# Attention and whitening on one core: the end of the stream rebuilt, with idle products between Newton's steps

## The chip, the core and the metric

The kernel runs on one core of a Trainium2 chip. The metric is the device time of one execution in microseconds (us), as the median of the runs; the profile is one further execution. TensorE is called PE in the rows (PEld is its weight loads), VectorE DVE, ScalarE ACT, GpSimd POOL, SyncE SP.

## The reference

`x` is (16, 64, 64, 256): 16 images of 4096 positions and 256 channels. Layer 0 is an attention block, layer 1 a whitening over all 65536 positions.

```python
theta = x @ w_theta                        # 4096 x 32 for each image
phi   = maxpool2x2(x @ w_phi)              # 1024 x 32
attn  = softmax(theta @ phi.T)             # 4096 x 1024
g     = maxpool2x2(x @ w_g)                # 1024 x 128
y     = sigma * ((attn @ g) @ w_out) + x

f     = y.reshape(n, 256).T - mean         # n = 65536
ff    = (1 - EPS) * (f @ f.T / (n - 1)) + EPS * eye(256)
L     = cholesky(ff, lower=True)
out   = (solve_triangular(L, eye(256), lower=True) @ f).T * gamma + beta
```

## The kernel before

**Stream.** `stream` takes the 128 tiles of 512 positions. For each tile TensorE makes scores, transposed scores, the attention product into `ps_oy` and the output projection `project_out`, all ordered by hand with semaphores. VectorE's `residual` adds `x` and leaves `y_val`; SyncE stores it to `yN` in device memory (`y_spill`) and GpSimd adds it to `y_sum` by an accumulating transfer. `y` is split into a rounded part and a remainder (`y_split`), and `moments_of` multiplies them, every second tile, into `ps_scores`; VectorE adds that to `moment`. For the last tile the code behind the loop rounds `o` (`round_o`), makes its remainder (`split_o`), projects, adds the residual in two halves, and splits `y` (`split_y`, `split_y_lo`).

**Between stream and whitening.** Each stage is a `Block`, and all engines meet in a barrier between two of them. After the stream the semaphores are cleared. A small block multiplies the moments of the last two tiles and adds them. `covariance` sums the columns of `y_sum` on TensorE, builds three 128x128 blocks of the covariance matrix on VectorE, and on SyncE issues 16 loads of `yN` into the room of `theta` and `y_split` (`y_slots`), for the whitening. `newton` finds the inverse Cholesky factor of each diagonal block by four Newton turns. Every step counts up one semaphore:

```python
after(base)
pe.matmul(ps_st[:, 0, 0:P], a, wT, start=True, stop=True).then_inc(s_f, 1)
after(base + 2)
pe.matmul(ps_st[:, 1, 0:P], wT, product, start=True, stop=True).then_inc(s_f, 1)
after(base + 4)
pe.matmul(ps_oy[:, 0, 0:P], step_T, w, start=True, stop=True)
pe.matmul(ps_oy[:, 1, 0:P], w, step_T, start=True, stop=True).then_inc(s_f, 1)
```

VectorE copies the first product to `product`, masks the second into `step_T`, and updates `w` and `wT` from the last two. Between the halves the coupling block and the second diagonal block (`schur`) are made. At the end one word, `settled_rows`, says whether both halves have settled; all engines load it, and only if they haven't is `eliminate` run (in the profiled execution it isn't).

**Whitening.** `fold` brings gamma and the mean into the factor, and `whiten` transposes and multiplies all 128 tiles, with tile `n + 16` loaded as soon as tile `n` is transposed.

Of the kernel before, what the change touches and what calls it, by code (L numbers as in the profile page):

```python
# [11 lines left out]
P = 128  # L12
NT = 512
# [6 lines left out]
def attention_whitening_kernel(nc, xT, xN, w_theta, w_phi, w_g, w_out, sigma, gamma, beta, outT):  # L20
# [53 lines left out]
    with ExitStack() as ctx:  # L74
# [208 lines left out]
        def moments_of(pe, acc, slot, first):  # L283


            for j in range(NC):
# [21 lines left out]
        def stream(img, opening=False, closing=False):  # L308
# [40 lines left out]
            def out_bank(t, half):  # L349

                return (t + half) % 2 if t == tiles - 1 else t % 2
# [5 lines left out]
            with nc.Block() as block:  # L357
                @block.sync
                def _(sp):
# [65 lines left out]
                    for half in range(2):  # L425
# [3 lines left out]
                                     y_val[:, last % 3, rows_of, :]).then_inc(s_yst[last % 3], 16)  # L429
                    for k in range(3):  # L430
# [6 lines left out]
                def _(pe):  # L437
# [126 lines left out]
                    def project_out(t, half):  # L564

                        if half == 0:
                            pe.wait_ge(s_olo, t + 1)
                        elif t < tiles - 1:
                            pe.wait_ge(s_y, 2 * t + 1)
                        else:  # L570
                            pe.wait_ge(s_y, 2 * t)
# [30 lines left out]
                    project_out(tiles - 1, 0)  # L602
                    project_out(tiles - 1, 1)

                @block.scalar
                def _(act):
# [70 lines left out]
                    for q in range(last_q):  # L677
# [21 lines left out]
                        if k is not None and k + 2 < loads:  # L699
                            split_x(k + 2)  # L700

                @block.vector
                def _(dve):
# [76 lines left out]
                    def round_o(t):  # L780
                        dve.wait_ge(s_av, MB * (t + 1))
                        dve.wait_ge(s_yps, 2 * (t - 1))
                        dve.tensor_copy(o_hi[:, t % 2, :], ps_oy[:, t % 2, :]).then_inc(s_ohi, 1)

# [32 lines left out]

                    def split_y_lo(t):
                        dve.wait_ge(s_yhi, t + 1)
                        dve.wait_ge(s_ylo, t)  # L820
                        dve.tensor_tensor(y_split[:, t % Y_RING, :, C:], y_val[:, t % 3, :, :],
                                          y_split[:, t % Y_RING, :, 0:C].bitcast(F32), ALU.subtract
                                          ).then_inc(s_ylo, 1)
# [55 lines left out]
                    round_o(tiles - 1)  # L879
                    split_o(tiles - 1)  # L880
                    residual(tiles - 1, 0)
                    residual(tiles - 1, 1)
                    split_y(tiles - 1)
                    split_y_lo(tiles - 1)

                @block.gpsimd
                def _(pool):
# [59 lines left out]
        stream(0, opening=True)  # L947
        stream(0, closing=True)


        s_rest = sem("s_rest")
        with nc.Block() as block:
            @block.tensor
            def _(pe):
                moments_of(pe, ps_scores[:, 0, :], Y_RING - 2, True)
                moments_of(pe, ps_scores[:, 0, :], Y_RING - 1, False).then_inc(s_rest, 1)

            @block.vector
            def _(dve):
                dve.wait_ge(s_rest, 1)  # L960
                dve.tensor_tensor(moments_flat, ps_scores[:, 0, 0:NT + UPPER], moments_flat,
                                  ALU.add).then_inc(s_rest, 1)

# [5 lines left out]
        hl = scratch[:, 0:3, :]  # L969
# [15 lines left out]
        off = more[:, 5, :]  # L985
        rinv = sb("rinv", [P, 1])
# [14 lines left out]
        for room in (theta[:, :, :].rearrange("p u n -> p (u n)"),  # L1001
# [24 lines left out]


def covariance(nc, s_f, y_sum, row_s, mean, hl, a_mat, moment, ident, ones, ps_scores, ps_st, ps_oy, total,
               y_slots, landed, yN):


    C = row_s.shape[1]
    CC = C // P
    with nc.Block() as block:
        @block.sync
        def _(sp):
            for k, slot in enumerate(y_slots):
                sp.dma_start(slot, yN[k]).then_inc(landed[k], 16)

        @block.tensor  # L1040
        def _(pe):
            for j in range(NC):
                last = pe.matmul(ps_oy[0:1, 0, 0:C], ones[:, 0:1], y_sum[:, j, :], start=(j == 0), stop=(j == NC - 1))
            last.then_inc(s_f, 1)
            for a in range(CC):
                for j in range(NC):
                    last = pe.matmul(ps_oy[:, 1, a:a + 1], y_sum[:, j, a * P:(a + 1) * P], ones[:, 0:1],
                                     start=(j == 0), stop=(j == NC - 1))
# [459 lines left out]
```

## Time and profile before

| | us |
|---|---|
| median of 3 runs (lowest, highest) | 2620.99 (2618.73, 2622.05) |
| the profiled execution | 2618.81 |
| its span, first to last instruction | 2617.1 |
| stream, to the last attention product | 2145.54 |
| from there to the first whitening product | 84.4 |

The mean granted clock of TensorE over the span is 0.979 of 2.4 GHz. TensorE is counted busy for 2509.4 us (96%), VectorE for 75%, ScalarE for 65% and GpSimd for 52%. A plain-f32 product stands in the profile as two records (x2), so a count of 8 there is four products. Line numbers (L1116) are those of the kernel before.

### The profile page before, as it was taken

How to read it: one execution, taken by the hardware profiler on the slowest of the kernel's cores; microseconds unless marked ns; L12 is line 12 of the kernel's file. 1: busy time of each engine (PE TensorE's matmuls, PEld its weight loads, DVE VectorE, ACT ScalarE, POOL GpSimd, SP SyncE). 2: the span in 40 equal slices, each digit the busy share in tenths (PEclk: the TensorE clock that was granted, in tenths of full speed). 3: DMA queues.
4: the chain of work that ended last, by engine and by line, in shares of the span. 5: the costliest groups of instructions: out<-in, count | busy, mean ns of one | idle time of the engine just before them, and what ended most of it. 6: DMA issues, size and time to landing. Idle time of an engine off the chain costs nothing. (4 is left out here: it accounts for less than half of the span.)

```text
span 2617.1 us, 36721 instructions
## 1 busy us (share of the span) xinstructions
PE 2509.4 (96%) x11139; PEld 1887.7 (72%) x11139; DVE 1965.7 (75%) x2634; ACT 1708.7 (65%) x2963; POOL 1369.2 (52%) x1160
## 2 busy tenths in 40 slices
PE   5999999999999999999999999999999985999998
PEld 3677777777777777777777777777777763888887
DVE  7678787878787878787878787878787753566665
ACT  4676767676767676767676767677766740555555
POOL 3465666666666666666666666666665550111111
PEclk8999999999999999999999999999999995999999
DMA  2444444454545454545454545454544443899995
GB/s 88 122 130 130 130 127 134 123 138 118 143 115 144 112 144 115 145 113 145 115 140 118 142 117 143 115 143 117 142 119 107 120 121 129 291 356 354 356 356 212
DMA packets 192459, 407.48 MB, mean 156 GB/s; under 512 B 89376, under 2 KB 93856, under 8 KB 192288
## 3 DMA queue, kind: packets, MB, share of 16 engines
q1 hardware_dynamic: 155424, 271.20, 32.8%
q0 software_dynamic: 36864, 134.23, 20.1%
q8 instruction: 79, 1.29, 0.2%
q14 instruction: 92, 0.75, 0.1%
HBM read 201.66 MB, written 134.22 MB: 128 GB/s over the span
## 5 line engine op out<-in xcount | busy, mean ns | idle before, releaser
L643 ACT ACTIVATE e_val<-ps_st 128x512 f32<-128x512 f32 x1024 | 594.3, 596 | 368.1 <-PE ps_st L532 366.7
L635 ACT ACTIVATE dump<-ps_scores,neg_max 128x1024 bf16<-128x1024 f32 x512 | 570.1, 1113 | 249.9 <-DVE neg_max L756 247.3
L756 DVE TENSOR_REDUCE neg_max<-ps_scores 128x1 fp32r<-128x1024 f32 x512 | 624.5, 1220 | 107.6 <-PE ps_scores L495 105.4
L908 POOL TENSOR_TENSOR e_lo<-e_val,e_hi 128x512 fp32r<-128x512 f32 x256 | 330.1, 1290 | 394.8 <-ACT e_hi L652 239.9
L561 PE MATMUL ps_oy<-e_val,g_val 128*128 128x512 f32 x1024 | 524.2, 593 | 0.0
L532 PE MATMUL ps_st<-theta,phi 97*128 97x512 f32 x1024 | 470.6, 460 | 7.6 <-PEq L944 3.7
L495 PE MATMUL ps_scores<-phi,theta 96*128 96x512 f32 x1024 | 390.4, 463 | 17.8 <-DVE g_pool L724 11.6
L903 POOL CAST e_hi<-e_val 128x512 fp32r<-128x512 f32 x384 | 263.7, 687 | 255.5 <-ACT e_val L643 145.5
L890 POOL TENSOR_TENSOR x_lo<-x_raw,x_hi 128x1024 fp32r<-128x1024 f32 x126 | 314.1, 2493 | 85.2 <-ACT x_hi L610 85.2
L920 POOL TENSOR_TENSOR y_split<-y_val,y_split 128x1024 fp32r<-128x1024 f32 x127 | 310.8, 2447 | 90.1 <-DVE y_split L816 90.1
L495 PEld LDWEIGHTS ps_scores<-phi,theta 96*128 96x128 f32 x1024 | 190.5, 192 | 160.6 <-issue 122.7
L532 PEld LDWEIGHTS ps_st<-theta,phi 97*128 97x128 f32 x1024 | 192.8, 188 | 106.3 <-issue 35.5
L1458 DVE TENSOR_TENSOR x_lo<-ps_scores,x_hi 128x1024 fp32r<-128x1024 f32 x128 | 156.8, 1225 | 138.0 <-ACT x_hi L1434 138.0
L777 DVE TENSOR_TENSOR e_lo<-e_val,e_hi 128x512 fp32r<-128x512 f32 x256 | 244.2, 954 | 18.5 <-POOL e_hi L903 17.1
L808 DVE SCALAR_TENSOR_TENSOR y_val<-ps_oy,recip,x_nat 128x256 f32<-128x256 f32 x512 | 221.3, 474 | 40.7 <-PE ps_oy L577 37.4
L289 PE MATMUL ps_scores<-y_split 128*128 128x512 f32 x520 | 222.0, 427 | 21.0 <-issue 13.0
L561 PEld LDWEIGHTS ps_oy<-e_val,g_val 128*128 128x128 f32 x1024 | 186.2, 191 | 32.0 <-issue 0.5
L551 PE MATMUL ps_oy<-e_hi,g_hi 128*128 128x512 f32 x512 | 203.5, 397 | 0.0
L552 PE MATMUL ps_oy<-e_hi,g_lo 128*128 128x512 f32 x512 | 202.2, 395 | 0.0
L557 PE MATMUL ps_oy<-e_lo,g_hi 128*128 128x512 f32 x512 | 202.2, 395 | 0.0
L290 PE MATMUL ps_scores<-y_split 128*128 128x384 f32 x520 | 176.7, 340 | 0.0
L1434 ACT CAST x_hi<-ps_scores 128x1024 fp32r<-128x1024 f32 x128 | 130.0, 1015 | 53.4 <-PE ps_scores L1398 50.4
(175 smaller groups left out, 4761.1 us busy)
## 6 DMA issues: line engine op xcount, KB each, us to landing
x_raw<-in_xT SPq DMA_DIRECT2D x128, 512.0 KB, 5.6
x_nat<-in_xN SPq DMA_DIRECT2D x128, 512.0 KB, 5.1
y_sum<-y_val POOLq DMA_DIRECT2D x128, 512.0 KB, 5.5
y_spill<-y_val SPq DMA_DIRECT2D x127, 512.0 KB, 3.4
theta<-y_spill SPq DMA_DIRECT2D x64, 512.0 KB, 6.4
y_split<-y_spill SPq DMA_DIRECT2D x64, 512.0 KB, 6.4
out<-y_val POOLq DMA_DIRECT2D x64, 512.0 KB, 6.1
out<-x_nat POOLq DMA_DIRECT2D x64, 512.0 KB, 6.0
```

The source lines that it names most:

```text
L289: pe.matmul(acc[:, 0:NT], y2[:, 0:P], y2, **flags)
L495: last = pe.matmul(acc[:, h * NT:(h + 1) * NT], theta[0:SHIFT, image % 2, c_in * P:(c_in + 1) * P], phi[0:SHIFT, image % 2, h * NT:(h + 1) ...
L532: pe.matmul(ps_st[:, q % 2, :], phi[0:SHIFT + 1, u, b * P:(b + 1) * P], theta[0:SHIFT + 1, u, place * NT:(place + 1) * NT], start=True, st ...
L561: pe.matmul(acc, g_val[:, u, b, :], e_val[:, q % RING, :], start=first, stop=last).then_inc(s_av, 1)
L635: act.activation(dump[:, k % 2, :], half_of("chunk", k), ACT.Exp, bias=neg_max[:, t % TURNS, j:j + 1].bitcast(F32), accum_out=total[:, t % ...
L643: act.activation(e_val[:, q % RING, :], ps_st[:, q % 2, :], ACT.Exp).then_inc(s_e, 1)
L756: dve.tensor_reduce(neg_max[:, t % TURNS, j:j + 1], half_of("chunk", k), AX.X, ALU.max, negate=True).then_inc(s_max, 1)
L777: dve.tensor_tensor(e_lo[:, slot, :], e_val[:, q % RING, :], e_hi[:, slot, :].bitcast(F32), ALU.subtract).then_inc(s_elo_dve, 1)
L890: pool.tensor_tensor(x_lo[:, k % 2, :, :], x_raw[:, k % 2, :, :], x_hi[:, k % 2, :, :].bitcast(F32), ALU.subtract).then_inc(s_xlo, 1)
L903: pool.tensor_copy(e_hi[:, splits(q) % SPLIT_RING, :], e_val[:, q % RING, :]).then_inc(s_ehi, 1)
L908: pool.tensor_tensor(e_lo[:, splits(q) % SPLIT_RING, :], e_val[:, q % RING, :], e_hi[:, splits(q) % SPLIT_RING, :].bitcast(F32), ALU.subtr ...
L920: pool.tensor_tensor(y_split[:, t % Y_RING, :, C:], y_val[:, t % 3, :, :], y_split[:, t % Y_RING, :, 0:C].bitcast(F32), ALU.subtract).then ...
```

## The change

The last tile goes by halves: `o` is rounded and projected by halves of 256 columns, ScalarE rounds `y` by halves, VectorE makes the remainders, and the moments of the last two tiles are multiplied inside the stream's block (`moments_of` gets a `half`). There is no clearing of semaphores and no barrier behind the stream, and no blocks of their own for moments, covariance and Newton: `summary_tensor`, `summary_vector`, `summary_scalar` and `summary_sync` are called at the end of the stream's block, with a semaphore for each kind of step. The matrix blocks are accumulated on TensorE, from the moments times `-TOTAL` on the diagonal and the outer product of the column sums. The last tile's columns are summed from `y_val`, not through `y_sum`. In a Newton turn `wT` comes before `w`. The test of the off-diagonals comes later in VectorE's order. `keep_busy` issues products of two weight tiles into a part of `ps_scores` that nothing reads.

```diff
@@ stream: sync, tensor, scalar, vector
+                    summary_sync(sp, last_q)
...
-                    project_out(tiles - 1, 0)
-                    project_out(tiles - 1, 1)
+                    last = tiles - 1
+                    acc, room = (ps_scores[:, (len(items) + k) % 2, :] for k in range(2))
+                    pe.transpose(ps_st[:, 1, 0:P], below[:, :], ident[:, :]).then_inc(p_below, 1)
+                    project_out(last, 0)
+                    project_out(last, 1)
...
+                    moments_of(pe, acc, (last - 1) % Y_RING, True)
+                    for half in range(2):
+                        pe.wait_ge(f_ylo, half + 1)
+                        done = moments_of(pe, acc, last % Y_RING, False, half)
+                    done.then_inc(f_mom, 1)
+                    pe.wait_ge(s_ysum, 16 * last)
+                    for j in range(NC):
+                        pe.matmul(ps_st[0:1, 0, 0:C], ones[:, 0:1], y_sum[:, j, :], start=(j == 0), stop=False)
+                    for j in range(NC):
+                        sums = pe.matmul(ps_st[0:1, 0, 0:C], ones[:, 0:1], y_val[:, last % 3, j, :], start=False,
+                                         stop=(j == NC - 1))
+                    sums.then_inc(f_sum, 1)
+                    summary_tensor(pe, acc, room)
...
+                    for half in range(2):
+                        act.wait_ge(s_y, 2 * last + half + 1)
+                        act.copy(y_split[:, last % Y_RING, 2 * half:2 * half + 2, 0:C],
+                                 y_val[:, last % 3, 2 * half:2 * half + 2, :]).then_inc(f_yhi, 1)
+                    summary_scalar(act)
...
-                    sum_y(tiles - 1)
-                    pool.wait_ge(s_ysum, 16 * tiles)
-
-            nc.all_engine_barrier(sems_to_clear=range(cleared[0].num, cleared[-1].num + 1))
+                    pool.wait_ge(s_ysum, 16 * (tiles - 1))
+
+            if opening:
+                nc.all_engine_barrier(sems_to_clear=range(cleared[0].num, cleared[-1].num + 1))
...
+        def summary_tensor(pe, acc, room):
+
+            def keep_busy(count):
+                for _ in range(count):
+                    pe.matmul(acc[:, NT:NT + P], w_g_hi[:, 0, :], w_g_lo[:, 0, :], start=True, stop=True)
...
+                pe.matmul(bank[k], minus_total, flat[:, hh:hh + P], start=True, stop=False)
+                pe.matmul(bank[k], minus_total, flat[:, hl:hl + P], start=False, stop=False)
+                pe.matmul(bank[k], flat[:, lh:lh + P], minus_total, start=False, stop=False)
+                if k == 0:
+                    pe.wait_ge(f_row, 1)
...
+            keep_busy(4)
...
+                for i in range(NEWTON_STEPS):
+                    turn, state = NEWTON_STEPS * half + i + 1, (NEWTON_STEPS + 1) * half + i + 1
+                    pe.wait_ge(f_wT, state)
+                    pe.matmul(ps_st[:, 0, 0:P], a, wT, start=True, stop=True).then_inc(p_product, 1)
+                    keep_busy(4)
+                    pe.wait_ge(f_product, turn)
+                    pe.matmul(ps_st[:, 1, 0:P], wT, product, start=True, stop=True).then_inc(p_error, 1)
+                    keep_busy(4)
+                    pe.wait_ge(f_step, turn)
+                    pe.wait_ge(f_w, state)
+                    pe.matmul(ps_oy[:, 1, 0:P], w, step_T, start=True, stop=True).then_inc(p_wT, 1)
+                    pe.matmul(ps_oy[:, 0, 0:P], step_T, w, start=True, stop=True).then_inc(p_w, 1)
+                    keep_busy(2)
+                pe.wait_ge(f_wT, (NEWTON_STEPS + 1) * (half + 1))
+                if half == 0:
+                    pe.wait_ge(f_a, 3)
+                    pe.matmul(bank[0], wT, a_mat[:, 1, :], start=True, stop=True).then_inc(p_b, 1)
+                    keep_busy(4)
...
+                    pe.matmul(bank[2], b_mat[:, :], w, start=True, stop=True).then_inc(p_x, 1)
+                    keep_busy(16)
...
+        def summary_sync(sp, last_q):
+
+            sp.wait_ge(s_st, last_q)
+            for k, slot in enumerate(y_slots):
+                if k == len(y_slots) - Y_RING * 2:
+                    sp.wait_ge(f_mom, 1)
+                sp.wait_ge(s_yst[k % 3], 16 * (k // 3 + 1))
+                sp.dma_start(slot, yN[k]).then_inc(landed[k], 16)
...
-        covariance(nc, sem("s_cov"), y_sum, row_s, mean, hl, a_mat, moment, ident, ones,
-                   ps_scores, ps_st, ps_oy, TOTAL, y_slots, landed, yN)
-        newton(nc, sem("s_newton"), a_mat, schur, above, below, ident, ones, product, step_T, off,
-               dcol, settled, settled_rows, w_inv, w_invT, b_mat, x_mat, w_10, ps_scores, ps_st, ps_oy)
-
-
-        nc.all_engine_barrier()
```

TensorE behind the last attention product, before (the two `L577` and the branches close the stream's block, `s_cov` is the covariance's semaphore):

```order
L577 MATMUL ps_oy<-w_o_hi,o_lo 128x256
L357 UNCONDITIONAL_BRANCH
L953 UNCONDITIONAL_BRANCH [waits barrier_Pool_Activation_PE_DVE_SP_release]
L289 MATMUL ps_scores<-y_split 128x512
L290 MATMUL ps_scores<-y_split 128x384
...
L952 UNCONDITIONAL_BRANCH
L1040 UNCONDITIONAL_BRANCH [waits barrier_Pool_Activation_PE_DVE_SP_release]
L1043 MATMUL ps_oy<-y_sum,ones 1x256 x4
L1047 MATMUL ps_oy<-ones,y_sum 128x1 x8
L1052 MATMUL ps_st<-row_s 128x256 [waits s_cov]
```

The same place now, from the last projection on (`x_raw` holds the diagonal of `-TOTAL`):

```order
L579 MATMUL ps_oy<-w_o_hi,o_lo 128x256
L289 MATMUL ps_scores<-y_split 128x512 [waits s_yhi,s_ylo,s_momadd,s_z]
L290 MATMUL ps_scores<-y_split 128x384
...
L289 MATMUL ps_scores<-y_split 128x512 [waits f_ylo]
...
L620 MATMUL ps_st<-y_sum,ones 1x256 [waits s_ysum]
L620 MATMUL ps_st<-y_sum,ones 1x256 x3
L622 MATMUL ps_st<-y_val,ones 1x256 x4
L1068 MATMUL ps_scores<-moment,x_raw 128x128 [waits f_eps,f_moment]
L1069 MATMUL ps_scores<-moment,x_raw 128x128
L1070 MATMUL ps_scores<-x_raw,moment 128x128
L1074 MATMUL ps_scores<-row_s 128x128 [waits f_row]
```

The barriers are gone from TensorE's order, half of the sums reads `y_val`, and the products that make the matrix stand where the products of one column stood.

A Newton turn on TensorE now (`x_raw` holds `product` and `step_T`, `e_val` holds `w` and `wT`):

```order
L1087 MATMUL ps_st<-e_val 128x128 [waits f_wT]
L1059 MATMUL ps_scores<-w_g_lo,w_g_hi 128x128 x4
L1090 MATMUL ps_st<-x_raw,e_val 128x128 [waits f_product]
L1059 MATMUL ps_scores<-w_g_lo,w_g_hi 128x128 x4
L1094 MATMUL ps_oy<-x_raw,e_val 128x128 [waits f_w,f_step]
L1095 MATMUL ps_oy<-e_val,x_raw 128x128
L1059 MATMUL ps_scores<-w_g_lo,w_g_hi 128x128 x2
```

Ten products of the weight tiles stand among the four of a turn, each group behind a product whose result VectorE takes.

## Rows read from the trace of the kernel before

**Rows 1.** By stretch: length; busy (instructions) of PE, PEld, DVE, ACT, POOL; clock, DMA share, GB/s.

```profile
2145.54:2156.73 11.19, 1.69 (x13) 1.48 (x13) 4.96 (x8) 0.00 (x0) 2.66 (x2) 0.76 0.66 154
2156.73:2163.89 7.16, 5.73 (x16) 4.76 (x16) 1.09 (x1) 0.00 (x0) 0.00 (x0) 0.66 0.00 0
2163.89:2176.84 12.95, 6.56 (x31) 3.96 (x31) 5.36 (x22) 0.00 (x0) 0.00 (x0) 0.68 0.93 353
2176.84:2220.41 43.57, 25.91 (x75) 17.66 (x75) 14.18 (x56) 1.69 (x3) 0.00 (x0) 0.50 0.22 88
2220.41:2229.93 9.52, 2.34 (x9) 1.86 (x10) 2.33 (x8) 0.00 (x0) 0.00 (x0) 0.50 0.02 5
2229.93:2233.34 3.41, 3.38 (x16) 3.27 (x16) 0.36 (x1) 1.01 (x1) 0.00 (x0) 0.50 0.13 19
...
2240.00:2600.00 360.00, 360.00 (x2079) 307.41 (x2078) 230.15 (x245) 208.00 (x245) 64.84 (x122) 1.00 0.95 338
```

**Rows 2.** Order of time, last tile: start, duration, engine, line, operation [idle before, releaser].

```profile
2145.58 0.69 DVE L783 CAST o_hi<-ps_oy 128x512 fp32r<-128x512 f32 x1 [1.07 <-PE ps_oy L557]
...
2147.05 0.39 PE L575 MATMUL ps_oy<-w_o_hi,o_hi 128*128 128x256 f32 x1 [1.51 <-DVE o_lo L787]
...
2148.16 1.66 DVE L808 SCALAR_TENSOR_TENSOR y_val<-ps_oy,recip,x_nat 128x256 f32<-128x256 f32 x4 [1.16 <-PE ps_oy L577]
...
2150.11 0.87 POOL L916 DMA_DIRECT2D y_sum<-y_val  x1 [2.79 <-DVE y_val L808]
...
2150.58 1.22 DVE L821 TENSOR_TENSOR y_split<-y_val,y_split 128x1024 fp32r<-128x1024 f32 x1
...
2156.76 0.77 PE L289 MATMUL ps_scores<-y_split 128*128 128x512 f32 x1 [8.03 <-PEq L944]
```

**Rows 3.** Order of time, moments and covariance.

```profile
2162.53 1.09 DVE L961 TENSOR_TENSOR moment<-ps_scores,moment 128x896 f32<-128x896 f32 x1 [10.72 <-PE ps_scores L290]
...
2163.94 1.89 PE L1043 MATMUL ps_oy<-y_sum,ones 128*1 128x256 f32 x8 [1.45 <-PEq L952]
...
2165.76 1.95 PE L1047 MATMUL ps_oy<-ones,y_sum 128*128 128x1 f32 x16
...
2167.74 0.41 DVE L1063 COPY row_s<-ps_oy 1x256 f32<-1x256 f32 x1 [4.12 <-PE ps_oy L1047]
```

**Rows 4.** Order of time, the first Newton turn and the next one's first product.

```profile
2179.18 0.80 PE L1116 MATMUL ps_st<-e_val 128*128 128x128 f32 x2 [1.85 <-DVE e_val L1163]
...
2180.02 0.29 DVE L1168 COPY x_raw<-ps_st 128x128 f32<-128x128 f32 x1 [0.89 <-PE ps_st L1116]
...
2183.34 0.80 PE L1116 MATMUL ps_st<-e_val 128*128 128x128 f32 x2 [0.58 <-DVE e_val L1175]
```

**Rows 5.** Order of time, between and behind the Newton halves.

```profile
2195.49 0.28 DVE L1175 SCALAR_TENSOR_TENSOR e_val<-e_val,ps_oy 128x128 f32<-128x128 f32 x1
...
2201.44 0.80 PE L1116 MATMUL ps_st<-e_val,x_raw 128*128 128x128 f32 x2 [2.18 <-DVE e_val L1163]
...
2220.28 0.13 DVE L1202 CAST settled_rows<-ps_scores 1x1 int32<-1x1 f32 x1
...
2224.63 0.29 DVE L1320 TENSOR_SCALAR e_val<-e_val,gam 128x128 f32<-128x128 f32 x1 [4.21 <-issue]
```

**Rows 6.** Order of time, plain-f32 products at the full clock: stream, whitening.

```profile
2143.12 1.02 PE L561 MATMUL ps_oy<-e_val,g_val 128*128 128x512 f32 x2
...
2242.32 1.03 PE L1398 MATMUL ps_scores<-ident,theta 128*128 128x128 f32 x8
```

**Rows 7.** Order of time, the first eight loads on SyncE's queue.

```profile
2163.89 5.40 SPq L1038 DMA_DIRECT2D theta<-y_spill  x8
```

**Rows 8.** Busy time by stretch, three single microseconds.

```profile
2146.00:2147.00 1.00, 0.00 (x0) 0.00 (x0) 0.96 (x2) 0.00 (x0) 1.00 (x1) 1.00 1.02 197
2151.00:2152.00 1.00, 0.00 (x0) 0.00 (x0) 0.81 (x1) 0.00 (x0) 0.00 (x0) 0.71 0.99 260
2168.00:2169.00 1.00, 0.73 (x2) 0.64 (x3) 0.22 (x2) 0.00 (x0) 0.00 (x0) 0.74 0.88 315
```

More of the change, by code:

```diff
@@ L281, in split_before, with moments_of @@
             return earlier[-n] if len(earlier) >= n else None
-        def moments_of(pe, acc, slot, first):
-            for j in range(NC):
+        def moments_of(pe, acc, slot, first, half=None):
+            for j in range(NC) if half is None else (2 * half, 2 * half + 1):
                 y2 = y_split[:, slot, j, :]
@@ L349, in out_bank @@
             def out_bank(t, half):
-                return (t + half) % 2 if t == tiles - 1 else t % 2
+                return (t + 1 - half) % 2 if t == tiles - 1 else t % 2
             def which(k):
@@ L878, in _ @@
                             split_g_lo(k)
[L879 to L884, printed above, removed]
+                    last = tiles - 1
+                    dve.wait_ge(s_av, MB * tiles)
+                    dve.wait_ge(s_yps, 2 * (last - 1))
+                    for half in range(2):
+                        cols = slice(half * C, (half + 1) * C)
+                        dve.tensor_copy(o_hi[:, last % 2, cols], ps_oy[:, last % 2, cols]).then_inc(f_ohi, 1)
+                        dve.wait_ge(f_ohi, half + 1)
+                        dve.tensor_tensor(o_lo[:, last % 2, cols], ps_oy[:, last % 2, cols],
+                                          o_hi[:, last % 2, cols].bitcast(F32), ALU.subtract).then_inc(f_olo, 1)
+                    dve.tensor_scalar(eps_ident, ident[:, :], WHITEN_EPS, None, ALU.mult).then_inc(f_eps, 1)
+                    dve.tensor_scalar(minus_total, ident[:, :], -float(TOTAL), None, ALU.mult).then_inc(f_eps, 1)
+                    residual(last, 0)
+                    residual(last, 1)
+                    for half in range(2):
+                        rows_of = slice(2 * half, 2 * half + 2)
+                        dve.wait_ge(f_yhi, half + 1)
+                        dve.tensor_tensor(y_split[:, last % Y_RING, rows_of, C:], y_val[:, last % 3, rows_of, :],
+                                          y_split[:, last % Y_RING, rows_of, 0:C].bitcast(F32), ALU.subtract
+                                          ).then_inc(f_ylo, 1)
+                    moments_done = sum(kind == "moments" for _step, kind, _k in items)
+                    dve.wait_ge(s_momadd, moments_done)
+                    summary_vector(dve, *(ps_scores[:, (len(items) + k) % 2, :] for k in range(2)))
                 @block.gpsimd
@@ L985, in attention_whitening_kernel @@
         off = more[:, 5, :]
+        eps_ident = more[:, 2, :]
+        minus_total = more[:, 6, :]
         rinv = sb("rinv", [P, 1])
@@ new lines, in attention_whitening_kernel @@
+        f_yhi = sem("f_yhi")
+        f_ylo = sem("f_ylo")
+        f_mom = sem("f_mom")
+        f_sum = sem("f_sum")
+        f_moment = sem("f_moment")
+        f_row = sem("f_row")
+        f_eps = sem("f_eps")
+        f_a = sem("f_a")
+        f_diag = sem("f_diag")
+        f_root = sem("f_root")
+        f_wT = sem("f_wT")
+        f_w = sem("f_w")
+        f_product = sem("f_product")
+        f_step = sem("f_step")
+        f_b = sem("f_b")
+        f_x = sem("f_x")
+        f_off = sem("f_off")
@@ new lines, in summary_scalar @@
+        def summary_scalar(act):
+            act.wait_ge(f_sum, 1)
+            act.copy(row_s[0:1, :], ps_st[0:1, 0, 0:C]).then_inc(f_row, 1)
+            for half in range(2):
+                act.wait_ge(f_diag, 3 * half + 3)
+                act.activation(dcol[:, 2:3], dcol[:, 1:2], ACT.Sqrt).then_inc(f_root, 1)
+        def summary_sync(sp, last_q):
[5 more added lines that the diff above has]
+                sp.dma_start(slot, yN[k]).then_inc(landed[k], 16)
@@ L1016, in attention_whitening_kernel @@
+        stream(0, opening=True)
+        stream(0, closing=True)
         rows = nc.values_load(settled_rows[0:1, 0:1], min_val=0, max_val=P,
```

311 lines of the change are left out of this document (124 added, 187 removed).

## The prediction

> **What bounds the kernel now.** I read the busy table by stretch first. From 2240 us on the whitening keeps TensorE full (360.00 us busy of 360.00) [rows 1]; it is left as it is, and so is the stream up to its last tile, whose products end at 2145.54 us. Between that and the first whitening product at 2229.93 us lie 84.4 us in which TensorE is busy for about half the time, and no other engine, nor the DMA, is full throughout [rows 1]. So that part is a chain, and its length is what can be won. The rows in order of time show its links. First the last tile: copy and remainder of `ps_oy`, output projection, residual, split, and a moment product that starts at 2156.76 us, 4.96 us after the split ended [rows 2]. Then the covariance, from the adding of the moments at 2162.53 us [rows 3] to Newton's first product at 2179.18 us [rows 4]. Then eight Newton turns, 4.16 us from one first product to the next [rows 4], and what lies between and behind the two halves [rows 5]. The granted clock comes last: 0.50, which is 1.2 GHz, from 2176.84 us to 2233.34 us, with TensorE counted busy for 25.91 of Newton's 43.57 us [rows 1].
>
> **The change part by part.** All times are of the profiled execution (2618.81 us; its span is 1.7 us shorter). The median of the runs is 2620.99 us, 2.2 us above it. A difference under 0.2% (5.2 us) is about what a measurement of this kernel can't tell from none.
>
> *Prices at 2.4 GHz.* A plain-f32 pass of 128 columns takes 3.38/16 = 0.21 us at 1.2 GHz [rows 1] and, eight in 1.03 us, about 0.11 us at 2.4 GHz [rows 6]. A Newton product is two passes and takes 0.80 us [rows 4], so 0.38 us of it is not streaming. At 2.4 GHz two passes of 512 columns take 1.02 us, of which 8 x 0.107 = 0.86 is streaming and 0.16 is not [rows 6]; but their weights were loaded ahead. A Newton product at 2.4 GHz thus takes between 0.21 + 0.16 = 0.37 and 0.21 + 0.38 = 0.59 us; I take 0.48, the middle, since its weights can't be loaded ahead and its tail is that of the other row. The Trainium skill, "TensorE: Matmul & The Clock Gate", section "Single matmul latency", gives (219 + N) cycles at 1.2 GHz and (398 + N) at 2.4 GHz, so that the part besides streaming hardly shrinks; for N = 512 that would save 0.23 us for a product where I take 0.32, an estimate by which the sum would be about 2 us less. The trace can't decide it, as no Newton product ran at 2.4 GHz; its 0.80 us is above the page's 0.61 for 1.2 GHz.
>
> *Last tile.* The round and remainder of `o` go by halves of 256 columns, about 0.41 us each (four ops of that width took 1.66 us, against 0.69 for 512) [rows 2]. The first half is done at 2146.5, its six projections (0.7 us) at 2147.35, beside the second half. VectorE then does two 128x128 scalings (0.3 us) ahead of the residual, which ends at 2149.3 instead of 2149.82. ScalarE rounds each half of `y` (0.65, as half of VectorE's 1.22 [rows 2]), the first while VectorE is still in the residual, and VectorE's second remainder ends at 2150.7. TensorE has meanwhile run the moments of the tile before and of the first half, and needs 0.95 us more: 2151.65 against 2162.5. Gone are the barrier, the clearing of semaphores, the wait for the last `y_sum` transfer issued at 2150.11 [rows 2], and 16 moment products at 1.2 GHz: **10.8 us**.
>
> *To Newton's first product.* VectorE's adding (1.09 us, now in two pieces) is hidden by the column sums on TensorE: 16 passes of 256 columns, 8 of which took 1.89 us [rows 3], so 3.8 us, to 2155.4. Four products give the first block of the matrix, the row copy (0.41 [rows 3]) hidden beside three of them: 2156.45. VectorE's scaling, diagonal, sum, reciprocal, ScalarE's root and the first `wT` take 1.8 us, to 2158.25; TensorE is through the other two blocks, the mean and four products of `keep_busy` (dummies, below) at 2158.6. So 6.95 us where 16.65 lay: **9.7 us**. The 20 small VectorE operations and a barrier are gone from the chain.
>
> *Newton.* A turn is now three links, since `wT` is made before `w` and `w` lies beside the next product: product 0.48, VectorE 0.29, two hand-overs of 0.04 to 0.05 (2180.02 - 2179.18 - 0.80 [rows 4]), so 0.87 a link, 2.6 us a turn. Eight turns: 8 x (4.16 - 2.6) = **12.5 us**. The dummies are costed at nothing: four of them at 0.11 us, the row of a 128-column pass, are 0.43 us, under the 0.56 us in which TensorE waits for its own tail and for VectorE. At 0.21 us each (were this type as slow as two of those passes) they would hold the next product up: 5.3 us over the turns, 1.2 elsewhere.
>
> *Between and behind.* From the last update of the first half to the next first product lay 5.95 us [rows 5]; the test of the off-diagonals moves behind the product that it held up, and I count 4.5: **1.4 us**. After the second half 0.4 us in the same way. One of two barriers goes ahead of the load of the settled rows (2220.28 to 2224.63 [rows 5]): 0.3 us, as the gap of 0.27 us between the end of the moments and the first load [rows 3, 7].
>
> *Transfers.* The 16 loads for the whitening are issued from 2149.4, eight of them behind the last stores, eight behind the moments. Eight issues took 5.40 us [rows 7]; 16 x 0.52 MB at the 353 GB/s of the covariance stretch [rows 1] are 24 us, which puts the last at 2174, some 20 us before the whitening. They cost nothing, and nothing is won by them. SP's wait for the moments holds only these loads. GpSimd's last transfer is left out; four sums read `y_val` instead (0.9 us, counted above).
>
> Sum: 10.8 + 9.7 + 12.5 + 1.4 + 0.4 + 0.3 = 35.1 us. That is 2583.7 us for the profiled execution and **2586 us** for the median.
>
> **Whether the clock stays up.** The clock held through TensorE's gap of 1.51 us at 2145.54 to 2147.05 [rows 2, 8], fell soon after 2151, when TensorE had done nothing since the projections of 2148, and fell again soon after 2168, behind 1.95 us of products of one column [rows 2, 3, 8]. At 1.2 GHz Newton's products never brought it back [rows 1]. In the new Newton turn the real products stream 0.85 of 2.6 us and ten dummies 0.5 or more, and no gap reaches 0.5 us; the state it starts from is the full clock of the moments and sums. That is nearer to the stretch that held than to those that fell, so I forecast that it holds.
>
> **The rivals.**
> (1) The dummies don't hold the clock: it falls at the column sums (their products also have one column of output) or in the first turns, and doesn't return. For it: Newton itself at 59% busy stayed low [rows 1]. A turn is then 3 x 1.18 = 3.54 us, from the starts of rows 4, and wins 5.0 instead of 12.5; 0.8 is lost between the halves and up to 1.5 before Newton. Gain 26 us: 2595 us. The same page, section "A second HAM failure mode: psum-queue depth-cycling", says that short idles between groups of products can make the clock swing; here such idles are under 0.5 us, and no row before shows a fall after one so short.
> (2) The clock holds, but dummies of 0.21 us stand ahead of the products: 6.5 us less, 2592 us. Against it: eight passes of the same width at 0.11.
> (3) Slower: the clock is low and the dummies are long. At d us each a turn grows by 2(4d - 0.58) + (2d - 0.16), with the 20 between the halves in all by 100d - 13.8 us. That eats the gain of 26 from d = 0.40 us on; at 0.45 the time is 2624 us. Against it: it takes twice the longest row, 0.21.
> (4) Little of the chain was really waiting: a new wait, such as the loads filling the DMA under a fetch of instructions, costs 12 us or more. Newton's first turns ran under the loads at the same 4.16 us [rows 4, 7], which speaks against it: about 2598 us.
>
> **How the numbers follow.** The forecast 0.62, with a range of its own of 2581 to 2591 (product 0.37 to 0.59: 24 x 0.11 = 2.6 us each way, and the same again for the other links). Rival 1 0.19, rival 2 0.11, rival 4 0.05, rival 3 and other ways to no gain 0.03. The range that holds 8 in 10 runs from 2580 (short products) to 2598 (rival 1 with its losses). All but the last group are faster by far more than 0.2%: faster 0.96, same 0.02, slower 0.02.
>
> **What would show it.** Right: the first moment product of the last tile before 2150, f32 sums of 3.8 us, Newton's first product near 2158.6, 2.6 us from turn to turn at clock 1.00, first whitening product near 2195. Wrong: clock 0.50 in Newton with turns of 3.5 us (rival 1), TensorE without idle ahead of each product (rivals 2, 3), or DMA as the last releaser of an engine there (rival 4). If the new order of sums left the test of the off-diagonals unmet, the elimination that is skipped now would run, 256 pivots one after another, and nothing here would hold.

## The result, and the profile after

The changed kernel takes 2587.64 us (median of 4 runs, 2584.92 to 2589.86) against 2621.52 us of the kernel before beside it (2618.73 to 2623.20): a ratio of 0.9871, with a 95% interval of 0.9854 to 0.9888, or 33.9 us. The forecast was 2586 us, in a range of 2580 to 2598. The profiled execution took 2587.64 us, with a span of 2586.0 us.

The stretches of the changed kernel, to be held against [rows 1] (columns as there). They run from the last attention product's end to the first moment product, to the end of the moment products, to Newton's first product, to the product of the settled test, to the whitening, to where the clock rose in it; the last is in the whitening:

```profile
2146.59:2149.18 2.59, 1.72 (x15) 1.59 (x13) 2.42 (x8) 0.00 (x0) 1.79 (x1) 1.00 1.03 223
2149.18:2152.95 3.77, 3.70 (x19) 2.72 (x18) 2.50 (x5) 1.24 (x2) 0.00 (x0) 1.00 0.77 230
2152.95:2161.10 8.15, 8.15 (x49) 5.25 (x49) 3.07 (x10) 1.85 (x3) 0.00 (x0) 1.00 1.01 394
2161.10:2187.57 26.47, 24.86 (x176) 21.25 (x175) 12.94 (x51) 0.20 (x1) 0.00 (x0) 1.00 0.47 188
2187.57:2197.01 9.44, 2.35 (x11) 1.89 (x10) 2.46 (x8) 0.00 (x0) 0.00 (x0) 0.53 0.02 5
2197.01:2205.18 8.17, 7.52 (x25) 6.27 (x26) 2.45 (x2) 2.02 (x2) 0.00 (x0) 0.50 0.42 128
2210.00:2570.00 360.00, 360.00 (x2077) 307.30 (x2076) 229.76 (x245) 208.01 (x245) 65.25 (x123) 1.00 0.94 337
```

The clock is 1.00 all through Newton. From Newton's first product to the writing of the settled word are 26.5 us where they were 41.1 (the 43.57 of [rows 1] begins 2.34 us ahead of that product). The clock falls behind Newton, and the whitening starts with 8.17 us at 1.2 GHz, where there were 3.41. In the loads' time the DMA is full (1.01; 0.93 before).

The chain from the last attention product to Newton's first product (start, duration, engine, line, operation, and the idle time before with its releaser):

```profile
2146.20 0.39 PE L558 MATMUL ps_oy<-e_lo,g_hi 128*128 128x512 f32 x1
...
2147.57 0.39 PE L577 MATMUL ps_oy<-w_o_hi,o_hi 128*128 128x256 f32 x1 [0.87 <-DVE o_lo L903]
...
2152.61 0.34 PE L290 MATMUL ps_scores<-y_split 128*128 128x384 f32 x1
2152.88 1.89 PE L620 MATMUL ps_st<-y_sum,ones 128*1 128x256 f32 x8
2153.06 0.69 DVE L1119 TENSOR_TENSOR moment<-ps_scores,moment 128x512 f32<-128x512 f32 x1 [1.34 <-PE ps_scores L290]
...
2154.61 1.89 PE L622 MATMUL ps_st<-y_val,ones 128*1 128x256 f32 x8
2156.43 0.49 PE L1068 MATMUL ps_scores<-moment,x_raw 128*128 128x128 f32 x2
...
2157.70 0.49 PE L1068 MATMUL ps_scores<-moment,x_raw 128*128 128x128 f32 x2
...
2159.29 0.29 DVE L1137 TENSOR_SCALAR e_val<-ident,dcol 128x128 f32<-128x128 f32 x1 [0.27 <-ACT dcol L1195]
...
2160.60 0.66 PE L1059 MATMUL ps_scores<-w_g_lo,w_g_hi 128*128 128x128 f32 x4
2161.10 0.43 PE L1087 MATMUL ps_st<-e_val 128*128 128x128 f32 x2
```

From 2149.18 us on TensorE hardly waits: moments, column sums, three blocks of four products (1.27 us a block), the mean, four dummies, Newton. `wT` (L1137) stood ready at 2159.58, 1.5 us before Newton's first product took it: here TensorE's own queue came last.

A Newton turn in the first half:

```profile
2166.28 0.49 PE L1087 MATMUL ps_st<-e_val 128*128 128x128 f32 x2
2166.52 0.64 PE L1059 MATMUL ps_scores<-w_g_lo,w_g_hi 128*128 128x128 f32 x4
2166.80 0.29 DVE L1145 COPY x_raw<-ps_st 128x128 f32<-128x128 f32 x1 [0.36 <-PE ps_st L1087]
2167.15 0.49 PE L1090 MATMUL ps_st<-x_raw,e_val 128*128 128x128 f32 x2
...
2168.02 0.49 PE L1094 MATMUL ps_oy<-x_raw,e_val 128*128 128x128 f32 x2
...
2168.89 0.49 PE L1087 MATMUL ps_st<-e_val 128*128 128x128 f32 x2
```

The link is 0.87 us (2166.28, 2167.15, 2168.02) and the turn 2.61 us, against 4.16 [rows 4]. The product is 0.49 us, against 0.80. No idle time stands at the products, since the four dummies fill it exactly; that the products wait for VectorE and not for them, this page alone can't say (the fourth and ninth experiments do).

Between and behind the halves:

```profile
2171.39 0.29 DVE L1161 SCALAR_TENSOR_TENSOR e_val<-e_val,ps_oy 128x128 f32<-128x128 f32 x1
...
2172.85 1.98 PE L1059 MATMUL ps_scores<-w_g_lo,w_g_hi 128*128 128x128 f32 x16
...
2175.59 0.49 PE L1087 MATMUL ps_st<-e_val,x_raw 128*128 128x128 f32 x2 [0.76 <-DVE e_val L1137]
...
2185.92 0.29 DVE L1161 SCALAR_TENSOR_TENSOR e_val<-e_val,ps_oy 128x128 f32<-128x128 f32 x1
...
2187.61 0.15 DVE L1187 CAST settled_rows<-ps_scores 1x1 int32<-1x1 f32 x1 [0.28 <-PE ps_scores L1111]
2191.77 0.28 DVE L1332 TENSOR_SCALAR e_val<-e_val,gam 128x128 f32<-128x128 f32 x1 [4.02 <-issue]
```

By these rows and those of before, with the places counted alike (in us; before, the last update of the second half started at 16.31 us from its first product, as in the first half [rows 4, 5]):

| stretch | before | after | won | forecast |
|---|---|---|---|---|
| last attention product's end to the adding of the moments | 16.99 | 6.47 | 10.5 | 10.8 |
| to Newton's first product | 16.65 | 8.04 | 8.6 | 9.7 |
| two halves, to the last update, and between them | 38.57 | 24.82 | 13.8 | 12.5 + 1.4 |
| behind, to the whitening's first product | 12.21 | 11.09 | 1.1 | 0.4 + 0.3 |
| sum | 84.42 | 50.42 | 34.0 | 35.1 |

The span is 31.1 us shorter. The other 2.9 us lie outside: the stream, whose code up to here is the same, ended 1.05 us later in this execution (2146.59 against 2145.54), and the whitening took 1.8 us more (388.99 against 387.14 us). That goes with its start at the low clock in every trace with the same whitening: 387.1 to 387.2 us where the start spends 2.7 to 3.8 us at 1.2 GHz (before, 1, 5, 6), 388.9 to 389.6 us where it spends 8.0 to 9.5 (after, 3, 4, 8, 9, 10, 12).

### The profile page after: what moved, and what is told of

It reads as the page before. It is cut to its first block and busy times, and to the rows that moved or that the text cites. A ratio compares the mean times of both kernels' runs of the same rounds, so it can differ in the third digit from the quotient of the medians.

```text
span 2586.0 us, 36924 instructions
## 1 busy us (share of the span) xinstructions
PE 2509.3 (97%) x11256; PEld 1891.9 (73%) x11256; DVE 1963.2 (76%) x2621; ACT 1710.3 (66%) x2966; POOL 1367.8 (53%) x1159
```

## The experiments

Each kernel is given as an edit of the changed kernel, unless it says otherwise. The kernel before beside them took 2619.4 to 2620.4 us.

**1. No dummies.**

```diff
-                for _ in range(count):
+                for _ in range(0):
```

> The changed kernel without any of its dummies; everything else as in it. Theory A, on which the forecast rests (the dummies hold the clock; rival 1 of the prediction is what happens without them): the granted clock falls to 0.50 by the first Newton turns, a product takes 0.80 us instead of 0.49, a turn 3.54 us instead of 2.62, and between the halves three products cost 0.31 us more each: 8 x 0.92 + 0.9 = 8.3 us, so about 2596 us. Theory B (the rebuilt end alone keeps TensorE dense enough, the dummies do nothing): clock 1.00 in Newton, turn 2.62 us, 2588 us.

2593.59 us (2592.88 to 2595.65), ratio 0.9904 (0.9888 to 0.9921). The products of the first turn and the first ones of the next two, and the clock in Newton:

```profile
2160.56 0.49 PE L1087 MATMUL ps_st<-e_val 128*128 128x128 f32 x2
2161.43 0.49 PE L1090 MATMUL ps_st<-x_raw,e_val 128*128 128x128 f32 x2 [0.38 <-DVE x_raw L1145]
2162.30 0.54 PE L1094 MATMUL ps_oy<-x_raw,e_val 128*128 128x128 f32 x2 [0.38 <-DVE x_raw L1155]
...
2163.22 0.79 PE L1087 MATMUL ps_st<-e_val 128*128 128x128 f32 x2
...
2166.75 0.79 PE L1087 MATMUL ps_st<-e_val 128*128 128x128 f32 x2
```

```profile
2160.56:2162.00 1.44, 0.98 (x5) 0.59 (x4) 0.60 (x4) 0.00 (x0) 0.00 (x0) 1.00 1.04 407
2162.00:2163.00 1.00, 0.70 (x4) 0.67 (x4) 0.37 (x2) 0.00 (x0) 0.00 (x0) 0.81 1.03 410
2163.00:2194.60 31.60, 22.59 (x68) 15.53 (x66) 12.55 (x47) 0.20 (x1) 0.00 (x0) 0.50 0.35 140
```

Theory A holds: the clock falls in the first turn, behind two idle times of 0.38 us, and the turns after it take 3.53 us. Without dummies the gain is 26.5 us against the kernel before beside it, so of the 33.9 us some 26 to 28 belong to the rebuilt order, and 6 to 7 to the dummies. No experiment takes the rebuilt order apart; its shares are read from the rows of the table. The loss of the dummies was 2.4 us less dear than expected, since the first turn still ran at the full clock (2.66 us), and since the whitening then spent 2.99 us at 1.2 GHz and not 8.17.

**2. The dummies alone, in the kernel before.**

```diff
@@ newton of the kernel before
                     pe.matmul(ps_st[:, 0, 0:P], a, wT, start=True, stop=True).then_inc(s_f, 1)
+                    keep_busy(4)
...
                     pe.matmul(ps_oy[:, 1, 0:P], w, step_T, start=True, stop=True).then_inc(s_f, 1)
+                    keep_busy(2)
```

(And 4 behind the second product, 4 and 16 between the halves.)

> The kernel before with the dummies alone: 4, 4 and 2 behind the products of a Newton turn, 4 and 16 between the halves, into a bank that nothing reads; the old order of everything else. Newton begins here at a low clock. Theory A (dummies can also raise the clock): it rises in Newton; at 1.00 the first two links of a turn are 0.31 us shorter each and the pair of products 0.55 us, so 4.16 becomes 2.99 us, and eight turns with the products between the halves give up to 10.3 us: 2611 us, somewhat more if the first turns still run low. Theory B (dummies only hold a clock that is already high): clock 0.50 through Newton, turn 4.16 us or slightly more, as four dummies at 0.21 us and the 0.38 us of a product pass 1.18 us by 0.04: 2621 to 2623 us.

2622.66 us (2619.86 to 2624.43), ratio 1.0010 (1.0000 to 1.0019). Newton with all around it, and first products:

```profile
2178.50:2220.00 41.50, 37.13 (x165) 35.83 (x166) 12.13 (x48) 0.89 (x3) 0.00 (x0) 0.50 0.21 83
```

```profile
2180.03 0.80 PE L1121 MATMUL ps_st<-e_val 128*128 128x128 f32 x2 [1.85 <-DVE e_val L1173]
...
2184.39 0.80 PE L1121 MATMUL ps_st<-e_val 128*128 128x128 f32 x2 [0.26 <-DVE e_val L1185]
```

Theory B: the clock stayed at 0.50, and the turn grew from 4.16 to 4.36 us, as the dummies at 1.2 GHz (0.22 us each) stood in the way. In the old order, where Newton begins at 1.2 GHz, the dummies gain nothing; in the rebuilt one, where it begins at the full clock, they are worth 6 to 7 us.

**3, 4. Twice and half the dummies in a turn.**

```diff
-                    keep_busy(4)
+                    keep_busy(8)
...
-                    keep_busy(2)
+                    keep_busy(4)
```

```diff
-                    keep_busy(4)
+                    keep_busy(2)
...
-                    keep_busy(2)
+                    keep_busy(1)
```

> The changed kernel with 8, 8 and 4 dummies in a Newton turn instead of 4, 4 and 2. Theory A (a dummy costs 0.11 us of TensorE's queue, hidden up to the next product's turn): a link cannot be shorter than 0.22 + 8 x 0.112 = 1.12 us where it was 0.87, the third link stays hidden (0.33 + 4 x 0.112 = 0.78): a turn of 3.1 us, 8 x 0.5 = 4 us more, 2591.6 us. Theory B (the link is set by VectorE whatever TensorE does in between): turn 2.62 us, 2588 us. At 0.21 us a dummy the turn would be 4.2 us and the time 2600 us.

> The changed kernel with 2, 2 and 1 dummies in a Newton turn; the 4 ahead of Newton and the 4 and 16 between the halves stay. Theory A1 (half of them is enough to hold the clock): clock 1.00, turn 2.62 us, 2588 us. Theory A2 (it is not): the clock falls to 0.50 in the first half of Newton, perhaps rises behind the 16 dummies between the halves, and the time is 2592 (four turns at 3.54 us) to 2596 us (all eight). Theory B (dummies do nothing at all): 2588 us too, but then without any dummies as well.

Twice: 2588.85, 2591.93, 2601.86 and 2603.40 us, with mean clocks of 0.992, 0.991, 0.986 and 0.986. Half: 2593.48 us at a mean clock of 0.988 in the profiled execution, and 2593.70, 2595.77 and 2597.01 us at 0.984 in the others (median 2594.73). The profiled executions, first that with twice as many:

```profile
2160.80 0.43 PE L1087 MATMUL ps_st<-e_val 128*128 128x128 f32 x2
2163.93 0.44 PE L1087 MATMUL ps_st<-e_val 128*128 128x128 f32 x2
...
2177.33 0.49 PE L1087 MATMUL ps_st<-e_val,x_raw 128*128 128x128 f32 x2 [0.76 <-DVE e_val L1137]
2182.36 0.73 PE L1087 MATMUL ps_st<-e_val,x_raw 128*128 128x128 f32 x2
2188.33 0.73 PE L1087 MATMUL ps_st<-e_val,x_raw 128*128 128x128 f32 x2
```

```profile
2178.28 0.49 PE L1087 MATMUL ps_st<-e_val,x_raw 128*128 128x128 f32 x2 [0.76 <-DVE e_val L1137]
2179.15 0.49 PE L1090 MATMUL ps_st<-x_raw,e_val 128*128 128x128 f32 x2 [0.21 <-DVE x_raw L1145]
```

At the full clock the eight dummies make the turn 3.13 us, as expected, 0.5 more than with four. A dummy takes 0.11 us: sixteen take 1.98 us and four 0.66 in the changed kernel's rows above. With two a link still takes 0.87 us, with 0.21 us idle ahead of the product and VectorE as its releaser. So four dummies do not hold the products up; that price was right. What was not expected: in both of these executions the clock held through the first half and fell 1 to 3 us into the second. With twice the dummies that is dear: 5.97 us a turn. The other three executions with half the dummies are another case. A mean clock of 0.984 is some 83 us at 1.2 GHz in the whole execution (twice 1 - 0.984, times 2594 us), where the profiled one's 0.988 is 62; by this estimate the clock fell some 20 us earlier in them, in the first half already, and their times are those without dummies (2592.88 to 2595.65). So here half the dummies did not hold it: theory A2, in three of four executions.

**5. The third block later.**

```diff
-            for k, (row, hh, hl, lh) in enumerate(blocks):
+            for k in range(2):
...
                     pe.matmul(ps_st[:, 0, 0:P], a, wT, start=True, stop=True).then_inc(p_product, 1)
-                    keep_busy(4)
+                    if turn == 1:
+                        block_part(2, 0)
+                    else:
+                        keep_busy(4)
```

(The same behind the second product; the mean behind the third; VectorE's parts at the turn's end.)

> The changed kernel, with the third block of the matrix and the mean moved behind Newton's first three products, in place of their dummies. Theory A (TensorE's own queue, not VectorE, set the first Newton product in the changed kernel: wT stood ready at 2159.6 us, and the product started at 2161.10 us behind 12 products and four dummies): it now starts 1.4 to 1.5 us earlier, counted from the last product of the column sums, and the time is 2586.2 us. Theory B (the product waits for wT): no change, 2588 us. In both VectorE's two operations on the third block and the mean stand in the first turn and may make it up to 0.3 us longer.

2587.56 us (2585.56 to 2588.43), beside 2588.02 of the unaltered kernel (8, below).

```profile
2155.22 1.89 PE L622 MATMUL ps_st<-y_val,ones 128*1 128x256 f32 x8
...
2160.25 0.49 PE L1087 MATMUL ps_st<-e_val 128*128 128x128 f32 x2 [0.58 <-DVE e_val L1149]
...
2163.35 0.49 PE L1087 MATMUL ps_st<-e_val 128*128 128x128 f32 x2
```

From the second half of the sums to Newton's first product 5.03 us, against 6.49: theory A, 1.46 us, and VectorE is the releaser now. The first turn is 0.5 us longer (3.10 against 2.56), where 0.3 was expected. The 0.9 us that remain are less than the runs' spread.

**6, 7, 11. Products up to the whitening, and an early tile.**

```diff
+                    for _ in range(4):
+                        pe.matmul(acc[:, NT:2 * NT], ident[:, :], flat[:, 0:NT], start=True, stop=True)
...
@@ fold
+            keep_busy(4)
             pe.wait_ge(s_f, 3)
...
+            keep_busy(10)
             pe.wait_ge(s_f, 7)
```

(Six more ahead of the settled test and four at the fold's end.) Kernel 7 is this with the edit of 5, 22 dummies between the halves, and the first tile's transposes in place of the ten:

```diff
-            keep_busy(10)
+            pe.wait_ge(landed[0], 16)
...
+                    last = pe.transpose(turned[:, a, j * P:(j + 1) * P], y_slots[0][:, j, a * P:(a + 1) * P], ident[:, :])
+            last.then_inc(s_turn, 1)
```

Kernel 11 is 7 without the four long products and the six ahead of them.

> The changed kernel with more products that nothing reads, behind Newton: six ahead of the last test, four f32 products of 512 columns (3.4 us) while the settled rows are loaded, and 18 short ones in the three waits of the fold. Theory A (the clock fell at 2188 us because TensorE had nothing to do, and the whitening's first 8.2 us at 1.2 GHz cost about 4 us): the clock holds, and the time is 2583.5 us. Theory B (the products stand in the way: TensorE reaches its load of the settled rows only behind them, and the fold starts late): up to 3.4 us later, 2587 to 2591 us. Theory C (the start of the whitening is bound by the splits on ScalarE and VectorE, so the clock matters little there): 2586 to 2588 us.

> Both of the edits above, 22 dummies between the halves instead of 16 (they leave 0.1 us of the 0.76 us idle there), and the eight transposes of the whitening's first tile moved into the fold, in the place of ten dummies. Theory A: 1.4 us from the third block, 4 us from the clock and 1.8 us (eight transposes at full clock) from the early tile: 2580.5 us. Theory B (the added products delay the fold by 1 to 3 us): 2583 to 2586 us.

> The version with the third block later, the early tile and 22 dummies between the halves, without the four f32 products of 512 columns and the six dummies ahead of them. Theory A (TensorE's load of the settled rows stood behind those four products and made the fold late): the load starts about 3.7 us earlier and the fold with it; 0.9 us from the third block and 1.3 us from the early tile remain against the changed kernel: 2585.5 us. Theory B (the fold's own dummies or the early tile are in the way too): 2587 to 2589 us.

6: 2591.54 us (2590.09 to 2595.11). 7: 2589.23 us (2588.84 to 2589.45), above what either of its theories gave. 11: 2586.60 us (2586.26 to 2587.70), ratio 0.9873 (0.9857 to 0.9890). The end of Newton in 6:

```profile
2186.50 3.70 PE L1115 MATMUL ps_scores<-moment,ident 128*128 128x512 f32 x8
2186.61 0.15 DVE L1190 CAST settled_rows<-ps_scores 1x1 int32<-1x1 f32 x1 [0.28 <-PE ps_scores L1112]
2193.96 0.29 DVE L1337 TENSOR_SCALAR e_val<-e_val,gam 128x128 f32<-128x128 f32 x1 [7.20 <-issue]
```

The clock did hold to 2194 us, but VectorE, which has none of the products in its queue, starts the fold 7.20 us behind the cast where it took 4.02: theory B. TensorE loads the settled rows only behind its products, and the other engines wait for it. Then the clock fell all the same, and the whitening began at 1.2 GHz, though for 3.8 us and not 8.2: in the profiles the whitening is 2.4 us shorter than in 8, but its first product of `x_hi` comes 5.5 us later after the last attention product. Without the four long products (11) the load is back at 3.74 us, and from the start of the last attention product to the whitening's first product proper (of `x_hi`) are 53.3 us, against 55.1 in the changed kernel's profile and 54.8 in that of 8. In the median that is no more than the spread: no version here beats the changed kernel by what can be told apart.

**8. The changed kernel again.** No edit.

> The changed kernel itself, unaltered, as a measure of the others beside it on the same chip: 2587.6 us again, and clock 1.00 through Newton, if the first result is typical. If the clock of the second half of Newton falls in some executions, as it did with half and with twice the dummies, those are 2592 to 2594 us.

2588.02 us (2587.28 to 2588.79), ratio 0.9873 (0.9857 to 0.9890), mean clock 0.990 or 0.991 in each execution, and 1.00 all through Newton in the profiled one, with 0.75 us idle between the halves.

**9, 10, 12. The stretch between the halves.**

Kernels 9 and 12 are those with half and with twice the dummies, and

```diff
-                    keep_busy(16)
+                    keep_busy(22)
```

Kernel 10 is the changed kernel, and

```diff
                     pe.matmul(bank[0], wT, a_mat[:, 1, :], start=True, stop=True).then_inc(p_b, 1)
-                    keep_busy(4)
...
-                    keep_busy(16)
```

> The kernel with 2, 2 and 1 dummies in a turn, and 22 instead of 16 between the halves, which leave 0.1 us of the 0.76 us idle there. Theory G (the clock fell in the second half because of what TensorE did between the halves): clock 1.00 in both halves, all turns 2.62 us, 2588 us. Theory D (half the dummies in the turns are too few, and the first half got through on what ran before it): the clock falls in the second half again, 2594 us.

> The changed kernel with 4, 4 and 2 dummies in the turns, and none of the 20 between the halves, where TensorE then stands idle for about 2.7 us ahead of the second half's first product. Theory G (the stretch between the halves decides): the clock falls early in the second half, its last three or four turns take 3.54 us, 2591 to 2592 us. Theory D (the dummies in the turns decide): clock 1.00 in both halves, 2588 us.

> The kernel with 8, 8 and 4 dummies in a turn, and 22 instead of 16 between the halves. With 16 it took 2589 and 2592 us at mean clocks of 0.992 and 0.991, and 2602 and 2603 us at 0.986, and in the profiled one of the latter the clock fell 1.2 us into the second half. Theory G (the 0.76 us idle between the halves was the cause there too): the clock holds in every execution, 2590 to 2592 us. Theory E (so many dummies are themselves a cause, or the fall has to do with neither): some executions at about 2602 us again.

9: 2588.31 us (2587.45 to 2589.29), where the same turns took 2594.73. 10: 2591.39 us (2589.56 to 2592.86), at mean clocks of 0.988, 0.988, 0.989 and 0.990. 12: 2591.10 us (2590.19 to 2593.25), none near 2602. Newton in 9, in 10 (the first product of its second half, the clock around it, and where the clock came back) and in 12:

```profile
2160.58:2186.00 25.42, 21.20 (x140) 17.37 (x139) 12.17 (x48) 0.20 (x1) 0.00 (x0) 1.00 0.50 199
```

```profile
2176.85 0.79 PE L1087 MATMUL ps_st<-e_val,x_raw 128*128 128x128 f32 x2 [2.49 <-DVE e_val L1137]
```

```profile
2176.00:2177.00 1.00, 0.15 (x1) 0.15 (x1) 0.69 (x4) 0.20 (x1) 0.00 (x0) 0.78 0.06 25
2177.00:2186.00 9.00, 9.00 (x43) 9.00 (x44) 2.61 (x9) 0.00 (x0) 0.00 (x0) 0.50 0.01 2
2186.00:2187.00 1.00, 1.00 (x8) 1.00 (x7) 0.29 (x1) 0.00 (x0) 0.00 (x0) 0.60 0.00 0
```

```profile
2161.04:2190.62 29.58, 29.44 (x260) 28.97 (x259) 12.26 (x48) 0.20 (x1) 0.00 (x0) 1.00 0.44 173
```

The profiled executions fit theory G. In 10, with the full number in the turns, the clock fell 2.2 us into the 2.49 us idle between the halves, so the turns alone do not keep it. In 9 and 12, with six more dummies there, it held through Newton, and no mean clock is below 0.990.

That the waits between the halves alone decide, and not the number in a turn, is not shown. 9 ran on another chip than 4 (4 and 11 in the record), as did 12 and 3 (14 and 11), and no unaltered kernel was run beside 3 and 4. Two of four executions of 3 kept the clock without the six. And up to the stretch between the halves 9 has the same code as 4, yet by the mean clocks three executions of 4 lost the clock ahead of it and none of 9 did: products that come later can't be the reason. What differs, the chip or the execution, is open.

## Why the prediction came out as it did

The time was 1.6 us above the forecast and inside its own narrow range. Some of that closeness is luck. By the profiled executions, from which the sum was made, it was 3.9 us above (2587.64 against 2583.7): the profiled execution before lay 2.2 us below its median, the one after on it. The chain fell 1.1 us short of the forecast, the whitening gave back 1.8, and the stream ended 1.05 later. By the steps:

- *A chain, whose length is what can be won*: right. Of the 34.0 us taken out of it 31.1 reached the end of the span, and the loads (last issued by 2160.64 us, DMA idle by 2175) were never waited for.
- *Last tile, 10.8 us*: 10.5. The first moment product stands at 2149.18, before the 2150 that was named, and the moments end at 2152.95, 0.25 us beyond the named 2151.65 and the stream's 1.05.
- *To Newton's first product, 9.7 us*: 8.6, the one term that was clearly mis-sized. The sums took 3.6 us as priced (3.8), but I let TensorE be through two blocks, the mean and four dummies at the pass price of 0.11 us. Here four products with two passes each take 1.27 us, 0.32 us a product on average and not 0.22, and the mean and the dummies 0.93 us more. So TensorE was 1.5 us later than VectorE's `wT` instead of 0.35, and experiment 5, which takes the third block, the mean and the four dummies out of that queue, gets 1.46 us. Those four dummies alone cost 0.5 us here: without them (1) the same stretch, from the second half of the sums on, is 6.00 us and not 6.49.
- *Newton and between, 12.5 + 1.4*: 13.8 in all, 12.0 in the halves up to their last updates and 1.75 between them. Product 0.49 us (0.48 taken), turn 2.61 (2.6). The Trainium skill, "TensorE: Matmul & The Clock Gate", section "Single matmul latency", has for a single bf16 product a nearly constant part beside the streaming, which by the estimate in the forecast saves 0.23 us; the trace has 0.80 - 0.49 = 0.31 us, so here more than the streaming shrank.
- *Dummies at nothing*: right within the turns (3, 4): 0.11 us each, 0.87 us a link with two or with four. The sign that the forecast named against it, TensorE without idle ahead of each product, was a bad one: it is there, and means nothing, as the four just fill the wait.
- *Whether the clock stays up*: it did, and through the sums' products of one column too. But the reason was half of one. I argued from the stream of the turns, where "no gap reaches 0.5 us", and passed over the 0.76 us between the halves. In the profiles of 3 and 4 the clock was lost just behind it. Nor is a gap under 0.5 us a safeguard: without dummies it fell behind two of 0.38 us, and with half of them, by the mean clocks, in the first half. Rival 1 was the live danger, and its price good: 2595 us, against 2593.59 without dummies.
- *Behind, 0.4 + 0.3*: 1.1. The test took 1.69 us instead of 2.53 from the last update to the cast; the load and the fold were 0.3 us shorter.
- *The whitening is left as it is*: missed. Its start at 1.2 GHz grew from 3.41 to 8.17 us, and 1.8 us were given back. I did not cost it, since the code is the same; but where in it the clock rises is not set by the code alone.
- *Readings that were off, without moving the sum*: twelve of the 16 moment products before ran at 1.2 GHz, not all, as the clock rose again at 2161.7; the four sums that read `y_val` take 1.8 us (2154.61 to 2156.43), not 0.9, and stand in the 3.8 at their right price; rival 3's 2624 us is counted from the profiled execution and would be 2626 from the median, as the other rivals are.

Rivals 2 to 4 didn't come: no dummy cost more than its 0.11 us at the full clock, and no engine waited for the DMA in Newton.

Open: why the clock was kept through the same 0.75 to 0.76 us in the profiles of the changed kernel (both), of 5 and of 6, while it was lost behind it in those of 3 and 4; why half the dummies held it through the first half in every execution of 9 and in one of four of 4; and what sets where the clock rises in the whitening.

## What to carry to other kernels

Price a dependent chain of small products link by link, but price the queue of independent products ahead of it as well, by a row of such products: there it was the engine's own queue, not the hand-over, that was last. Idle products are free as long as they are shorter than the wait they stand in, but not in a queue that comes last itself. They kept a clock here that was already up; watch the longest wait left between them as well as their number, and run more than one execution, as one profile can keep the clock where others lose it. Don't put them ahead of a load of a register on the same engine (6: 7.20 us instead of 4.02).

## What the runs showed of the hardware

- Products that nothing reads did not raise the clock in the old order (2: 41.5 us at 0.50, TensorE counted busy for 37.1), and in 3 it stayed at 0.50 for 22 us with TensorE counted busy throughout; in 10 it rose after some 10 us, in turns with four dummies and TensorE counted busy for 9.00 of 9.00 us. Being counted busy didn't tell one from the other.
- The same code at the whitening's start spent 2.7 (5), 3.0 (1), 8.2 (after), 8.5 (9), 9.3 (10) and 9.5 us (8) at 1.2 GHz, and the mean clocks of experiment 5 differ within one kernel: two executions of 0.992 at 2585.56 and 2586.78 us, two of 0.990 at 2588.34 and 2588.43 us. The Trainium skill, "TensorE: Matmul & The Clock Gate", section "What's actually happening", says that the monitor's window runs freely and does not start with the kernel, and that the point of change therefore varies by 0.5 us either way. That the point of change varies agrees; the spread from 2.7 to 9.5 us, over different kernels, is far wider, so that more than this may be at work.
- From the writing of the settled word to VectorE's first operation of the fold, with the load of the word by all engines and the branch between them, are 3.7 to 4.2 us in every trace but two: 7.20 and 7.39 us in 6 and 7, where 3.7 us of products stand ahead of the load on TensorE.
